# Attention round: the product of rows and softmax weights takes its weights from PSUM

**Profiler page.** The page is one execution under the profiler, slowest core; times in us unless marked ns, Lnnn a source line. Parts: engine busy times, 40 slices in busy tenths (PEclk is TensorE's granted clock), DMA queues, the critical chain, the costliest instruction groups (busy, mean ns, idle before and its releaser), DMA issues. The chain is left out here.

```text
span 5913.5 us, 110361 instructions
## 1 busy us (share of the span) xinstructions
PE 4231.7 (72%) x25432; PEld 3517.7 (59%) x25433; DVE 2686.1 (45%) x10126; ACT 1773.1 (30%) x5020; POOL 4150.9 (70%) x4271
## 2 busy tenths in 40 slices
PE   5688888878778877466666667666666657877786
PEld 3577777767767777455555555555555545555554
DVE  8734334343333332455656566454544552224222
ACT  0122222222222222344444445444444430002001
POOL 3177777757777777477777773777777757776777
PEclk6699999999999999656565667888888878888998
DMA  3266566551121221233333332233232334444443
GB/s 84 59 171 153 157 162 159 151 132 53 52 52 52 53 53 50 64 83 83 83 83 83 83 81 56 90 96 100 88 100 87 98 128 143 140 138 134 148 136 106
DMA packets 383068, 594.88 MB, mean 101 GB/s; under 512 B 120483, under 2 KB 289988, under 8 KB 372420
## 3 DMA queue, kind: packets, MB, share of 16 engines
q0 software_dynamic: 133120, 276.30, 17.9%
q1 hardware_dynamic: 245156, 310.79, 17.9%
q10 hardware_dynamic: 4128, 1.75, 0.1%
HBM read 519.07 MB, written 69.42 MB: 100 GB/s over the span
## 5 line engine op out<-in xcount | busy, mean ns | idle before, releaser
L1418 PE MATMUL PS<-ROOM 128*128 128x128 f32 x8320 | 1053.2, 284 | 130.3 <-ACT ROOM L1019 98.9
L1418 PEld LDWEIGHTS PS<-ROOM 128*128 128x128 f32 x8320 | 994.5, 197 | 189.6 <-ACT ROOM L1019 107.6
L846 POOL DMA_INDIRECT GB<-table,IDX x832 | 804.8, 967 | 317.1 <-issue 252.6
L1019 ACT COPY ROOM<-PS 128x512 f32<-128x512 f32 x1040 | 609.2, 586 | 1019.1 <-PE PS L1432 1017.6
L846 POOL DMA_INDIRECT GB<-in_x,IDX x416 | 404.6, 973 | 295.2 <-ACT IDX L993 160.5
L2083 DVE TENSOR_TENSOR ROOM<-ROOM,PS 128x128 f32 x312 | 89.6, 287 | 991.2 <-PE PS L1442 964.3
L1432 PE MATMUL PS<-OH,GB 128*128 128x256 f32 (+1 forms) x1664 | 370.2, 386 | 229.4 <-DMA GB<-table,IDX 172.4
L806 POOL DMA_INDIRECT GB<-table_gat,IDX x416 | 428.1, 1029 | 127.6 <-issue 126.2
L818 POOL DMA_INDIRECT GB<-table,IDX x416 | 395.0, 950 | 170.1 <-issue 124.9
L806 POOL DMA_INDIRECT H<-table_gat,IDX x416 | 422.7, 1016 | 126.8 <-issue 124.9
L846 POOL DMA_INDIRECT ROOM<-table,IDX x416 | 411.4, 989 | 126.8 <-issue 125.3
(11 more groups left out here) (415 smaller groups left out, 7976.7 us busy)
## 6 DMA issues: line engine op xcount, KB each, us to landing
H<-one_over SPq DMA_DIRECT2D x416, 128.0 KB
ROOM<-one_over SPq DMA_DIRECT2D x416, 128.0 KB
neighbours<-ROOM SPq DMA_DIRECT2D x26, 1700.0 KB
ROOM<-neighbours SPq DMA_DIRECT2D x26, 1700.0 KB
PACK<-neighbours SPq DMA_DIRECT2D x26, 1700.0 KB
ROOM<-local_row SPq DMA_DIRECT2D x104, 256.0 KB
GB<-table,IDX POOLq DMA_INDIRECT x1248
ROOM<-table,IDX POOLq DMA_INDIRECT x832
```

The costliest lines, as they stand in the source:

```text
L846: pool.indirect_dma_start(out=r.rows[c][:, j * P:(j + 1) * P], out_offset=None, in_=r.dram[:, :], in_offset=bass.IndirectOffsetOnAxis(ap=I ...
L1019: act.copy(to.rearrange("p r (j d) -> p r j d", j=r.per), of.rearrange("p (j d r) -> p r j d", j=r.per, d=NEAR))\
L1418: ins = nc.tensor.matmul(PS[:, 4, 0:P], r.near[1 - b][:, t * P:(t + 1) * P], r.weights[:, t * P:(t + 1) * P], start=t == 0, stop=t == r.re ...
```

**Starting point.**

| what | value |
|---|---|
| median of 3 runs | 5914.25 us (5908.54 to 5919.48) |
| profiled execution, time and span | 5915.28 us, 5913.5 us |
| busy over the whole span | PE 72%, DVE 45%, ACT 30%, POOL 70% |
| products of a batch, VectorE L2245, first and last start | 2476.5 us, 3567.5 us |
| granted TensorE clock in 2600 to 3500 us | 0.60 of full speed |
| gathers of the round, POOL L806 | 832 in two groups, means 1029 and 1016 ns, idle before them 127.6 and 126.8 us |
| exponentials of a batch, ACT L1113, 128x128 | mean 309 ns |

**Task.**

```python
h = (x @ lin_w.T).reshape(n, HEADS, HEAD_DIM)
logits = leaky_relu(a_src[src] + a_dst[dst], 0.2)
seg_max = segment_max(logits, dst, num_segments=n)
e = exp(logits - seg_max[dst])
denom = segment_sum(e, dst, num_segments=n)
alpha = e / denom[dst]
agg = segment_sum(h[src] * alpha[:, :, None], dst, num_segments=n)
```

**Modification.** ScalarE writes the 64 exponentials of the edges a second time, first, into bank 7 of PSUM. VectorE's product takes them from there instead of from SBUF. The two small rescaling matmuls move from bank 7 to the end of bank 2, which also holds the window of batch k-2 until VectorE has added it. So TensorE waits, ahead of these matmuls, until that window has been added, and ahead of the next window until VectorE has copied the factors.

```diff
--- before.py
+++ after.py
@@ -1110,6 +1110,7 @@
             def soften(k, b):
 
                 act.wait_ge(soft_d, at(SOFT_D, k, "diff"))
+                act.activation(PS[:, 7, 0:TH], ZD[:, 0, :], ACT.Exp)
                 act.activation(MW[:, b, :, P:MW_COLS].rearrange("p j (t h) -> p t j h", t=2),
                                ZD[:, :, :].rearrange("p t (j h) -> p t j h", h=HEADS), ACT.Exp).then_inc(soft_a, 1)
                 act.wait_ge(soft_d, at(SOFT_D, k, "rd"))
@@ -1528,6 +1529,7 @@
             def total(k, b, flag):
 
                 absorb(acc_a, at(ONE, k))
+                absorb(soft_d, at(SOFT_D, k, "rs"))
                 with pe.If(flag > 0):
                     pe.wait_ge(r_gat.agg_free, k * G + TWO)
                     nc.tensor.transpose(PS[:, 2, 0:P], ACC_OUT[:, 0:P], ident[:, :])
@@ -1560,8 +1562,9 @@
                     nc.tensor.matmul(PS[0:TH, 4, 0:SLOTS], sel64[:, :], ROW_B[:, :], start=True, stop=True).then_inc(chain_p, 1)
                 if 1 <= now <= BATCHES:
                     absorb(soft_a, at(SOFT_A, k - 1, "exp8"))
-                    nc.tensor.matmul(PS[:, 7, 0:1], sel128[:, :], RE[:, :], start=True, stop=True)
-                    nc.tensor.matmul(PS[0:2 * HEADS, 7, 2:3], sel16[:, :], RE[:, :], start=True, stop=True).then_inc(scale_p, 1)
+                    absorb(r_gat.agg_free, (k - 1) * G + TWO)
+                    nc.tensor.matmul(PS[:, 2, 2 * P:2 * P + 1], sel128[:, :], RE[:, :], start=True, stop=True)
+                    nc.tensor.matmul(PS[0:2 * HEADS, 2, 2 * P + 2:2 * P + 3], sel16[:, :], RE[:, :], start=True, stop=True).then_inc(scale_p, 1)
                     absorb(soft_d, at(SOFT_D, k - 1, "m"))
                     absorb(hot_a, at(ONE, k - 1))
                     absorb(acc_a, at(ONE, k - 3))
@@ -2241,10 +2244,11 @@
                 b = c % 2
                 dve.wait_ge(soft_a, at(SOFT_A, k, "exp"))
                 own = MW[:, b, :, P + HEADS:MW_COLS]
+                shares = PS[:, 7, 0:TH].rearrange("p (j h) -> p j h", h=HEADS)
                 dve.tensor_tensor(own, own, last(start[:, bass.ds(k * G, G)], HEADS), ALU.mult).then_inc(soft_d, 1)
                 dve.tensor_tensor(MW[:, b, :, 0:P].rearrange("p j (h c) -> p j h c", c=HD),
                                   gat_rows(c)[:, :, 0:P].rearrange("p j (h c) -> p j h c", c=HD),
-                                  MW[:, b, :, P:P + HEADS].unsqueeze(3).to_broadcast([P, G, HEADS, HD]), ALU.mult)                    .then_inc(soft_d, 1)
+                                  shares.unsqueeze(3).to_broadcast([P, G, HEADS, HD]), ALU.mult)                    .then_inc(soft_d, 1)
 
             def tile_maxima(k, b, at_i):
 
@@ -2298,7 +2302,7 @@
             def rescale_of(k):
 
                 dve.wait_ge(scale_p, at(ONE, k))
-                dve.tensor_copy(RS[:, :], PS[:, 7, 0:4:2]).then_inc(soft_d, 1)
+                dve.tensor_copy(RS[:, :], PS[:, 2, 2 * P:2 * P + 4:2]).then_inc(soft_d, 1)
 
             def rescale_sums(k, base, before):
```

**Estimate beforehand.** GpSimd's gathers bound the round at 42.4 us a turn; after the change the chain would, 38.6 plus 3.4 making 42.0 us. That saves some 10 us, less further waits: 5910 us, range 5882 to 5945 us.

**Outcome.** The edit saved 0.59% of the run time.

The changed kernel takes 5881.47 us (median of 8 runs, 5874.45 to 5889.06) against 5917.38 us for the kernel before (8 runs, 5908.54 to 5923.47). The ratio is 0.9941, 95% interval 0.9931 to 0.9952: 36 us faster. "Faster by over 0.2%", which came about, had a chance of 0.35.

The account below looks back on a forecast made before the run.

Parts of the forecast that it names:

- Faster by over 0.2%: Whole kernel: one of three outcomes, chance 0.35, beside within 0.2% at 0.35 and slower by over 0.2% at 0.30.
- GpSimd sets the pace before: Attention round, kernel before: 32 gathers with their gaps take 42.4 us, a turn of four batches; VectorE waits for them.
- The product holds the gather, and PSUM ends that: Gathers during VectorE's product: one PSUM operand removes 2.5 us excess a turn, 65 us over 26; GpSimd's turn about 39.9 us.
- TensorE waits for the window's addition, 0.85 us a slot, and ScalarE adds 0.2 us: Chain of the other engines: matmuls start 0.85 us later, second exponential adds about 0.2 us; 3.4 us a turn, reaching 42.0.
- the base: Chain before the additions: a slot without a late gather takes 9.35 us, scan to scan; turn without gather waits 38.6 us.
- the additions: Delays added to the chain: 0.85 us from TensorE in three slots, 0.2 us from ScalarE in four, 3.4 us a turn.
- VectorE's restart hides TensorE's delay: At the turn of the loop: TensorE's 0.85 us does not show, so it counts three times a turn.
- The feared delay of 1.3 us a slot: Strongest way to slower: 1.3 us a slot instead of 1.05, also at the loop's turn; turn 43.6 us, time 5945 us.
- What GpSimd gives, the chain takes: Attention round: GpSimd's gain is used up by the longer chain, leaving 42.0 us a turn against 42.4 us.
- The balance of -10 us: Attention round: net of gain and cost, -0.4 us a turn, some -10 us, partly eaten by small losses of further waits.

Follow-up runs that it names:

- constant weights: Kernel before with the product's weights read from 64 columns of PSUM bank 5 filled once ahead of the loop, softmax weights left out: 5870.35 us, ratio 0.9907.

**Why the prediction was right in direction and too small.**

The main cause of the 36 us: VectorE's product of rows and weights, with both operands in SBUF, held up the indirect gather that GpSimd started meanwhile, and GpSimd set the pace of the attention round. With one operand in PSUM it holds none. The number that shows it: the changed kernel with this operand alone put back to SBUF ran at 1.0003 times the time of before, against 0.9941 with it in PSUM, and its gathers' excess (what all 832 took beyond 0.945 us each) was 66.0 us against 5.0 us. TensorE's granted clock does not explain it: between 2500 and 3500 us it was 0.60 before and 0.66 after, but still 0.64 with the operand put back, at the time of before.

**GpSimd sets the pace before.** Right. A turn of four batches took 42.41 us in the trace; the prediction had 42.4 us from 32 gathers and their gaps.

**The product holds the gather, and PSUM ends that.** Right in mechanism and, for the whole, in size. In the kernel before, 87 gathers started between 0.1 and 1.0 us into a product; each of them ended 0.80 to 0.82 us after the product's end. In the changed kernel 97 started there, with a mean of 0.944 us. The excess fell from 64.5 to 5.0 us, where 65 us was expected to go. Only 50 us of the 64.5 lay in gathers that started inside the product. The rest lay in gathers that started elsewhere, most of them held by shorter VectorE instructions that read the same as before; it fell from 14.5 to 5 us, which the operand's place does not explain and a changed phase may.
**TensorE waits for the window's addition, 0.85 us a slot, and ScalarE adds 0.2 us.** This is the term that was mis-sized. The prediction put the chain of the engines other than GpSimd at 42.0 us a turn after the change; the trace has 40.97 us, 1.0 us less, which is 27 us over 26 turns and about the size of the difference between the predicted 5910 us and the 5881 us. (The sum itself gave 5904 us; the 6 us for further waits did not come, and the kernel before measured 3 us more in the 8 runs.) Two parts of it were too dear. A turn has four slots, one batch each, and the base was one slot of 9.35 us picked from one turn, where the two slots that waits for gathers touch least took 9.20 and 9.18 us on average. And the additions were 0.83 us, not 1.05: the three ordinary slots of a turn take 10.02 us on average in the changed kernel and 9.27 us with the operand in PSUM and no wait, so the wait costs 0.75 us; with constant weights, and so without the second exponential, they take 9.16 us, so the exponential costs 0.11 us. The slot at the loop's turn took 10.9 us, against the 10.8 us that the sum left for it; that VectorE's restart hides TensorE's delay there fits this but was not tested alone. The feared delay of 1.3 us a slot did not come (and 38.6 and four times 1.3 would make 43.8 us a turn, about 5951 us, not 43.6 and 5945).

**What GpSimd gives, the chain takes.** Right in kind, too strong. The balance of -10 us was the difference of two larger terms, with a chance of 0.30 left for slower, so the direction was close to even in the prediction itself. With the operand in PSUM and no wait GpSimd needs 40.3 us a turn, where 39.9 was predicted; the chain with the wait stops at 41.0 us. With the exponentials in free columns of another bank, so that TensorE need not wait, the kernel took 5864.17 us, a ratio of 0.9908: the wait gave back some 17 us of about 54 us.

**What the sum could not see.** It treated the parts as additive. They are not: TensorE's wait alone (the rescaling matmuls moved to bank 2 and nothing else), with the product still reading SBUF, made the kernel 0.52% faster, and the second exponential alone made it 0.18% slower, since each moves the product against the gathers, and a gather that starts in a product is held for anything between nothing and 0.93 us by where it starts. With the wait alone 41 of 104 products met a late gather, with the exponential alone 96, before 88. With the operand in PSUM the product's phase no longer matters, and the wait is only a cost. The counts and times are measured; why TensorE's wait keeps the product in a harmless phase is argued: it makes a slot 10.0 us, and 8 free gathers with their gaps take 9.99 us.

**What to carry to other kernels.**

Where GpSimd's gathers set the pace, look at the timeline for gathers that are longer than the rest and at what VectorE runs at that moment; an operand in PSUM can be worth more than a shorter instruction. Let the copy in PSUM go into a bank whose readers and writers are already ordered around it, since a wait bought for the place took a third of the gain here. And when two engines hold each other up by phase, a part tested alone can show the wrong sign: here an added wait alone was 30 us faster, and with the rest of the change it costs 17 us.

**What was not expected of the hardware.**

A gather held by the product takes up again after the product ends and then needs 0.80 to 0.83 us, whatever it had waited, where a free one takes 0.94 us in all. What the product can hold seems to lie early in a gather but not at its very start: where TensorE's wait was added alone, a gather that started 0.04 us before the product took its plain 0.94 us. That is not so every time. Of the 29 gathers of that kernel that started up to 0.15 us before a product, 26 took 0.94 to 1.00 us and three 2.08 to 2.17 us. VectorE's timeline around one of them, and the gather:

```profile
3504.67 0.20 DVE L2246 TENSOR_TENSOR ROOM<-ROOM,PACK 128x64 f32<-128x64 f32 x1
3504.81 1.21 DVE L2247 TENSOR_TENSOR ROOM<-H,ROOM 128x1024 f32<-128x1024 f32 x1
```

```profile
3504.76 2.08 POOL L806 DMA_INDIRECT GB<-table_gat,IDX  x1 [0.30 <-ACT IDX L1137]
```

It started while a short product with both operands in SBUF ran (L2246) and ended 0.82 us after the long one did, as if one hold had passed into the next. The two longest gathers of the kernel before, 2.59 and 2.60 us, started 0.56 and 0.57 us ahead of the product and ended in the same way. What sets such a gather apart from the others is open.

The shorter scans with both operands in SBUF hold gathers too: in the kernel before, the 52 gathers that started while the last scan of a batch (0.47 us) ran took 1.09 us on average. The 46 that started in the scan ahead of it, of the same shape (0.48 us), took only 0.95 us: all but one of them started 0.27 us into it or later, when little of it was left, and the one that started 0.01 us into it took 0.94 us.
